# A feed-forward layer with per-batch channel mixing: float16 row-tiled mixing from step 3 on, a table of two positions written in step 1, and outputs made one step later

**Trace summary.** One profiled execution on the slowest core, in us unless ns is written; L12 is line 12 of the kernel. 1 busy time (PEld: TensorE's weight loads), 2 busy tenths in 40 slices (PEclk: granted clock), 3 DMA queues, 4 the chain that ended last, 5 costly groups with the idle time before them and its releaser, 6 DMA issues.

```text
span 163.6 us, 4275 instructions
## 1 busy us (share of the span) xinstructions
PE 152.2 (93%) x1350; PEld 88.1 (54%) x1350; DVE 126.2 (77%) x307; ACT 113.7 (70%) x302; POOL 84.8 (52%) x128
## 2 busy tenths in 40 slices
PE   6899997999879999999999999999999999999930
PEld 2687885657534556454645455454645454554510
DVE  6979999896755968868695959687786969596664
ACT  3976895936549777777868696877777786957260
POOL 3524666958328374654728182836556381806330
PEclk9999999999999999999999999999999999999997
DMA  5985007039260342617162433435161705330113
GB/s 161 308 189 200 8 6 256 2 140 357 111 207 4 123 166 81 210 36 262 32 194 80 149 123 138 151 96 192 58 231 36 252 20 172 121 144 8 66 64 128
DMA packets 12587, 21.61 MB, mean 132 GB/s; under 512 B 1849, under 2 KB 2842, under 8 KB 12570
## 3 DMA queue, kind: packets, MB, share of 16 engines
q1 hardware_dynamic: 11034, 18.81, 33.4%
q0 software_dynamic: 960, 1.67, 3.9%
q10 hardware_dynamic: 576, 0.92, 1.7%
HBM read 11.96 MB, written 9.44 MB: 131 GB/s over the span
## 4 chain that ended last, share of the span: by engine, by line
PE 74%; DVE 10%; DMA 6%; issue 3%; ACT 2%; POOL 1%; SPq 1%; DVEq 0%; POOLq 0%; ACTq 0%
PE z_ps L1164 7%; PE z_ps L1166 7%; PE z_ps L1158 7%; PE hz_ps L1158 7%; PE hz_ps L1164 7%; PE hz_ps L1166 7%; PE m_ps L1202 5%; PE m_ps L1204 4%; PE m_ps L1203 4%; PE hu_ps L1191 3%; PE hu_ps L1189 3%; PE hu_ps L1190 3%; PE hu_ps L1063 3%; PE hz_ps L1063 3%; DMA b_raw<-in_b_lora 3%
## 5 line engine op out<-in xcount | busy, mean ns | idle before, releaser
L474 POOL TENSOR_TENSOR resid<-z_sb,x_sb 128x512 f32<-128x512 f32 x32 | 40.6, 1286 | 52.1 <-DVE x_lo L896 42.2
L601 ACT ACTIVATE z_squares<-z_sb 128x512 f32<-128x512 f32 x32 | 20.3, 635 | 13.4 <-DVE z_sb L908 10.4
L429 POOL DMA_INDIRECT mix<-mix_table,index_now x24 | 23.4, 976 | 8.1 <-issue 3.4
L1164 PE MATMUL z_ps<-w_lo,ht_hi 128*128 128x512 f16 (+1 forms) x64 | 24.4, 381 | 0.0
L1158 PE MATMUL z_ps<-w_hi,ht_hi 128*128 128x512 f16 (+1 forms) x64 | 24.4, 380 | 0.0
L1166 PE MATMUL z_ps<-w_hi,ht_lo 128*128 128x512 f16 (+1 forms) x64 | 24.3, 380 | 0.0
L950 DVE SCALAR_TENSOR_TENSOR out_sb<-m_ps,gam,resid 128x512 f32<-128x512 f32 x31 | 23.0, 746 | 0.1
L1158 PE MATMUL hz_ps<-w_hi,ht_hi 128*128 128x512 f16 (+1 forms) x60 | 22.8, 380 | 0.0
L1166 PE MATMUL hz_ps<-w_hi,ht_lo 128*128 128x512 f16 (+1 forms) x60 | 22.8, 380 | 0.0
L1164 PE MATMUL hz_ps<-w_lo,ht_hi 128*128 128x512 f16 (+1 forms) x60 | 22.8, 380 | 0.0
L606 ACT ACTIVATE m_squares<-m_ps 128x512 f32<-128x512 f32 x32 | 19.0, 595 | 3.4 <-PE m_ps L1204 3.3
(11 more groups left out here) (164 smaller groups left out, 321.3 us busy)
## 6 DMA issues: line engine op xcount, KB each, us to landing
x_sb<-in_x SPq DMA_DIRECT2D x32, 256.0 KB, 2.9
out<-out_sb SPq DMA_DIRECT2D x31, 256.0 KB, 2.0
mix_table<-spread SPq DMA_DIRECT2D x4, 256.0 KB, 3.1
w_raw<-in_w_t ACTq DMA_DIRECT2D x3, 256.0 KB, 3.0
mix<-mix_table,index_now POOLq DMA_INDIRECT x24, 2.5
w_raw<-in_w_t SPq DMA_DIRECT2D x1, 256.0 KB, 4.9
a_raw<-in_a_t SPq DMA_DIRECT2D x1, 256.0 KB, 5.3
bias_all<-in_bias SPq DMA_DIRECT2D x1, 256.0 KB, 4.6
```

The lines of the kernel that those rows point to most:

```text
L429: nc.gpsimd.indirect_dma_start(out=mix16[par][j][:, :, :, :].rearrange("p h n c -> p (h n c)"), out_offset=None, in_=table16, in_offset=ba ...
L474: nc.gpsimd.tensor_tensor(resid[par][j][:, :], z_sb[j][:, :], x_sb[q][j][:, :], ALU.add)\
L601: nc.scalar.activation(z_squares[j][:, :], z_sb[j][:, :], ACT.Square, accum_out=sumsq[:, 0, j:j + 1]).then_inc(z_squared[j], 1)
L1164: nc.tensor.matmul(z_ps[j], h_hi[:, k, rows_j], wt_lo[:, k, :], start=False, stop=False)
```

**Timings so far.**

- median of 3 runs: 163.61 us (163.36 to 164.03)
- profiled execution: 165.43 us, span 163.6 us
- granted TensorE clock: 0.994 of full
- busy, share of the span: TensorE 93%, VectorE 77%, ScalarE 70%, GpSimd 52%
- TensorE busy in 24 to 28 us: 2.81 of 4.00 us
- TensorE busy in 44 to 48 us: 2.66 of 4.00 us
- TensorE busy in 52 to 150 us: all of it
- chain that ended last: TensorE 74%, VectorE 10%, DMA 6%
- gather into `mix16`, issue to landing: median 2.5 us (24 of them)

**Reference program.**

```python
h = einsum('bct,bcd->bdt', x, weights[cond])     # 128 x 32 x 512
z = einsum('bsd,od->bso', h, W) + b              # W: 512 x 512
u = einsum('bsd,edr->ebsr', h, A)                # 8 experts, rank 16: 128 columns in all
m = einsum('ebsr,ero,e->bso', u, B, p_scores)
gamma = minimum(0.5 * norm(z) / (norm(m) + 1e-6), 1.0)   # norms over the last axis
out = x + z + gamma * m
```

**Modification.** The constants move float16 mixing from step 4 to step 3 and let all steps but the last make their outputs in the following step. Because only two of the four positions of a tile meet in one 64-row mixing, the table keeps two positions instead of four, with rows half as long (128 float16 elements instead of 256). The table's high parts are made in step 1 as before, its low parts and its write move from step 2 to step 1, the split of `b` into float16 moves into step 2, and the first gathers from the table (for step 3) are issued in step 2 after the cast of the sums. The order of ScalarE's squares in steps 0 and 1 stays as it was.

```diff
@@ -20,8 +20,8 @@
 PAIRS = 2
 EPS = 1e-6
 FIRST_HALF = 2
-FIRST_MIX16 = 4
-FIRST_OUT_LATE = 3
+FIRST_MIX16 = 3
+FIRST_BIAS_LATE = 2
 X_SETS = 4
 X_DOWN = 2.0 ** -4
 ONE_BIT = 1 << 23
@@ -83,6 +83,8 @@
         b_lo = sb("b_lo", [P, O], F32R)
         p_col = sb("p_col", [P, 1])
         per_row = mix_rows.shape[0] // P
+        spots = nbatch // PAIRS
+        table_row = 2 * spots * chan
         w16_hi = sb("w16_hi", [P, K, O], F16)
         w16_lo = sb("w16_lo", [P, K, O], F16)
         a16_hi = sb("a16_hi", [P, K, R], F16)
@@ -115,15 +117,15 @@
         back = slots(sb, "back", 2, [P, 2, TILES])
         x16_hi = slots(sb, "x16_hi", TILES, [P, feat], F16)
         x16_lo = slots(sb, "x16_lo", TILES, [P, feat], F16)
-        mix16 = [slots(sb, f"mix16_{par}_", TILES, [P, 2, nbatch, chan], F16) for par in range(2)]
+        mix16 = [slots(sb, f"mix16_{par}_", TILES, [P, 2, spots, chan], F16) for par in range(2)]
         eps16_base = sb("eps16_base", [P, 1])
         r_rows = sb("r_rows", [P, TILES], I32)
-        block_size = per_row * 2 * P + chan
-        spread = sb("spread", [P, nbatch * block_size // 2])
+        block_size = per_row * table_row + chan
+        spread = sb("spread", [P, spots * block_size // 2])
         spread16 = spread[:, :].bitcast(F16)
-        spread_own = spread16.rearrange("p (n f) -> p n f", f=block_size)[:, :, 0:per_row * 2 * P]\
+        spread_own = spread16.rearrange("p (n f) -> p n f", f=block_size)[:, :, 0:per_row * table_row]\
             .rearrange("p n (i h m) -> p n i h m", i=per_row, h=2)
-        table16 = nc.dram_tensor("mix16_table", (nbatch * mix_rows.shape[0], 2 * P), F16).ap()
+        table16 = nc.dram_tensor("mix16_table", (spots * mix_rows.shape[0], table_row), F16).ap()
         spread_off = sb("spread_off", [P, 1], I32)
         mix_index16 = sb("mix_index16", [P, tiles], I32)
         scaled_row = slots(sb, "scaled_row", TILES, [P, chan])
@@ -325,7 +327,11 @@
 
         def out_late(s):
 
-            return not isinstance(s, int) or FIRST_OUT_LATE <= s < steps - 1
+            return not isinstance(s, int) or s < steps - 1
+
+        def bias_late(s):
+
+            return not isinstance(s, int) or s >= FIRST_BIAS_LATE
 
         def quads(eng, step):
 
@@ -347,6 +353,10 @@
             return ht[:, :, j * P:(j + 1) * P].rearrange("p k (a c) -> p a k c", a=PAIRS)
 
         pair_banks = [two[:, :, 0:O // PAIRS].rearrange("p a (k c) -> p a k c", k=K) for two in two_banks]
+
+        def gathers16(quad, q):
+
+            return 2 * quad + q // 2 - (1 if q % 2 != FIRST_MIX16 % 2 else 0)
 
         @block.sync
         def _(sp):
@@ -382,11 +392,11 @@
                         load_x(s + 2, (q + 2) % X_SETS, j)
                 if isinstance(s, int) and s == FIRST_MIX16 - 2:
                     sp.wait_ge(spread_hi_done, 1)
-                    sp.wait_ge(spread_lo_done, nbatch)
-                    for n in range(nbatch):
+                    sp.wait_ge(spread_lo_done, spots)
+                    for n in range(spots):
                         at = slice(n * mix_rows.shape[0], (n + 1) * mix_rows.shape[0])
                         sp.dma_start(table16[at, :].rearrange("(p i) d -> p (i d)", i=per_row),
-                                     spread16[:, n * per_row * 2 * P:(n + 1) * per_row * 2 * P])\
+                                     spread16[:, n * per_row * table_row:(n + 1) * per_row * table_row])\
                             .then_inc(table16_in, 16)
                 for j in range(TILES if has_next else TILES - 1):
                     sp.wait_ge(out_done[j], s + 1)
@@ -476,9 +486,13 @@
 
                 if has_after_next and mix_half(s):
                     for j in range(TILES):
-                        pool.wait_ge(mix16_in[par][j], 16 * (2 * quad + q // 2 - 1))
+                        pool.wait_ge(mix16_in[par][j], 16 * gathers16(quad, q))
                 if has_next and in_half(s + 1):
                     cast_sums(s)
+                if isinstance(s, int) and s == FIRST_MIX16 - 1:
+                    pool.wait_ge(table16_in, 16 * spots)
+                    for j in range(TILES):
+                        gather16(1 - par, j, index_now[1 - par][j][:, 0:1])
                 for j in range(TILES):
                     if has_next and not mix_half(s + 1):
                         spread_next(s, par, j)
@@ -496,9 +510,9 @@
                         pool.wait_ge(index_done[j], s + 1)
                 residual(1)
                 if has_after_next:
-                    if isinstance(s, int) and s == FIRST_MIX16 - 2:
-                        pool.wait_ge(table16_in, 16 * nbatch)
                     for j in range(TILES):
+                        if isinstance(s, int) and s == FIRST_MIX16 - 2:
+                            continue
                         if mix_half(s + 2):
                             gather16(par, j, index_now[par][j][:, 0:1])
                         else:
@@ -574,7 +588,7 @@
                 act.wait_ge(spread_zeroed, 1)
                 act.wait_ge(up_mix_done, 1)
                 nc.scalar.activation(spread_own[:, :, :, 0, 0:chan],
-                                     lines[:, :, :].unsqueeze(1).to_broadcast([P, nbatch, per_row, chan]),
+                                     lines[:, :, :].unsqueeze(1).to_broadcast([P, spots, per_row, chan]),
                                      ACT.Copy, scale=up_mix[:, 0:1]).then_inc(spread_hi_done, 1)
 
             def step(s, quad, q, has_next, has_after_next):
@@ -653,7 +667,7 @@
                     split_lines16()
                 if has_next:
                     split_ht(0, s + 1)
-                    if out_late(s):
+                    if bias_late(s):
                         square_m(0)
                         split_ht(1, s + 1)
                         square_z(1)
@@ -743,8 +757,8 @@
             dve.wait_ge(index_summed, 1)
             nc.vector.tensor_copy(mix_index[:, :], index_ps).then_inc(mix_index_done, 1)
             nc.vector.memset(ones_all[:, :], 1.0).then_inc(ones_all_set, 1)
-            nc.vector.tensor_scalar(spread_off[:, :], part_no[:, :], chan.bit_length() - 1,
-                                    mix_rows.shape[0].bit_length() - 1, ALU.logical_shift_right,
+            nc.vector.tensor_scalar(spread_off[:, :], part_no[:, :], chan * (spots - 1),
+                                    (mix_rows.shape[0] // chan).bit_length() - 1, ALU.bitwise_and,
                                     ALU.logical_shift_left).then_inc(spread_off_done, 1)
 
             def split_w(k):
@@ -964,10 +978,10 @@
                     sum_a()
                 if was is not None:
                     output(was, 0)
+                if isinstance(s, int) and s == 2:
+                    split_b16()
                 if has_next and in_half(s + 1):
                     next_scales(s, par)
-                if isinstance(s, int) and s == FIRST_MIX16 - 2:
-                    split_lines16()
                 if has_next and was is not None:
                     output(was, 1)
                 if isinstance(s, int) and s == 1:
@@ -998,20 +1012,13 @@
                     add_bias(1)
                     split_ht(0, s + 1)
                     if isinstance(s, int) and s == 1:
+                        split_lines16()
                         split_w16(K - 1)
                     if first:
                         fixed_scales()
                     split_ht(1, s + 1)
                     if first:
                         split_a16()
-                    if not out_late(s):
-                        dve.wait_ge(root_done, s + 1)
-                        recip_m(s, every, 1)
-                        gamma(s, every, 1)
-                        output(s, 0)
-                        if isinstance(s, int) and s == 1:
-                            split_b16()
-                        output(s, 1)
                 else:
                     dve.wait_ge(root_done, s + 2)
                     recip_m(s, slice(0, 1), 1)
@@ -1059,9 +1066,8 @@
                     for x16, part, nth in ((x16_hi, 0, 0), (x16_hi, 1, 1), (x16_lo, 0, 2)):
                         for a in range(PAIRS):
                             rows_a = slice(a * size, (a + 1) * size)
-                            own = slice(a * nbatch // PAIRS, (a + 1) * nbatch // PAIRS)
                             last = nc.tensor.matmul(two_banks[j][:, a, to_k], x16[j][rows_a, at],
-                                                    mix16[par][j][rows_a, part, own, :],
+                                                    mix16[par][j][rows_a, part, :, :],
                                                     start=(nth == 0), stop=(nth == 2))
                 last.then_inc(h_done[j], 1)
 
@@ -1208,7 +1214,7 @@
                     next_q = (q + 1) % X_SETS
                     next_quad = quad + (q + 1) // X_SETS
                     if mix_half(s + 1):
-                        mix_channels16(j, s + 1, 2 * next_quad + next_q // 2 - 1, 1 - par)
```

(1 more changed line is left out.)

**After the run.** The kernel now needs 0.86% less time.

| | before | after |
|---|---|---|
| median of 20 runs | 163.87 us (163.19 to 165.53) | 162.37 us (161.94 to 164.27) |
| ratio | | 0.9914, 95% interval 0.9889 to 0.9939 |
| the profiled execution, and its span | 165.43 us, 163.6 us | 164.2 us, 162.4 us |

The change makes the kernel 0.9% faster, 1.5 us by the medians, where 3 us were forecast.

The account below looks back on a forecast made before the run. The prediction took TensorE to set the time from step 2 on, so only its waits or longer work in the first four steps could pay. It summed 163.61 - 1.2 - 2.15 + 0.3 = 160.6 us, range 159.4 to 162.3 us.

Parts of the forecast that it names:

- The wait of 1.2 us before the mixing for step 2 goes: Step 1: TensorE's 1.2 us wait for GpSimd's tile mix goes, as VectorE's step 0 outputs move behind bias addition and scales.
- Step 3 loses 2.15 us: Mixing for step 3 to that for step 4: 11.09 us to 8.94 us; 1.3 us waiting for the cast, the rest float32 mixing.
- 0.3 us are lost to gathers that land late and to VectorE's two splits: Steps 1 to 3: 0.3 us charged for added splits and gathers; table write estimated at 3 us against 5.96 us.
- The sum: Whole kernel: 163.61 - 1.2 - 2.15 + 0.3 = 160.6 us, the end of the program not touched.
- The way to the other side: Step 3: smaller table also takes 6 us, gathers come 4.7 us late, TensorE waits, about 165 us; chance of slower 0.06.

**Why the prediction was wrong.**

The change is faster, as forecast, but by 1.5 us and not by 3. The forecast took off 1.2 us for a wait of TensorE before the mixing for step 2 and 2.15 us in step 3, and added 0.3 us. The step that failed is the 2.15 us: 1.3 us of it were a wait that the first profile of the kernel before shows and a second one does not. The main cause of what was measured: TensorE gets from the mixing for step 1 to that for step 2 1.12 us sooner, because a wait there is gone, and through step 3 0.88 us sooner, because it mixes in float16; in between 0.55 us are lost to VectorE's splits.

Of the three parts of the change the smaller table does most by itself: put alone into the kernel before, with nothing else of the change, it took 162.69 us against 165.01 us of before in the same batch, a ratio of 0.9871 (0.9821 to 0.9922), as much as the whole change brings (0.9914, 0.9889 to 0.9939) as far as these intervals can tell. In the traces it has 1.14 of the 1.45 us between the mixings for steps 1 and 4. The other two parts together bring little beside it, 0.6 us by the spans (160.5 us with the small table alone, 159.9 us with all), and neither brought anything without the other: with the late outputs alone, and the large table, the kernel took 170.05 us against 164.43 us, and with float16 mixing from step 3 on and the small table, but outputs at the end of their step, 164.38 us against the same. The late outputs with the small table, and float16 mixing from step 4 on as before, were not run.

Point by point, by two executions near the lowest time of either kernel (163.23 us before, 161.72 us after):

- *The wait of 1.2 us before the mixing for step 2 goes, because VectorE no longer makes both outputs of step 0 first.* The size was right: step 1 to 2 became 1.12 us shorter. The reason holds, but is not the only one. With the late outputs alone, the large table kept, the stretch went from 11.57 to 10.31 us and the wait was gone. With the small table alone the outputs stay where they were, and the same stretch still loses 1.03 us (10.54 us). What I had not seen: GpSimd zeroed the large image of the table for 1.88 us, and held a 128x2 operation of VectorE to its end, 1.20 us; with a memset of 0.57 us, over before that operation starts, it takes 0.17 us. Either cure alone takes the wait away, and both together (10.45 us) give no more than one.
- *Step 3 loses 2.15 us.* This is the step that failed. I took 1.3 us of it, a wait for the cast of the sums behind gathers that wait for the table, from one profiled execution of 165.43 us, and subtracted it from a median of 163.61 us. In an execution of 163.23 us the wait is not there at all: the same gathers came 4.58 us after the table's first issue instead of 5.96 us. There step 3 takes 9.82 us and not 11.19 us, and it falls to 8.94 us: 0.88 us, what mixing in float16 costs less, as forecast for that part. The profiled execution was 1.8 us over the median, more than the whole wait, so the wait could have been part of that excess; it was counted in full all the same. How often it comes is not known from two profiles.
- *0.3 us are lost to gathers that land late and to VectorE's two splits, put down as one charge and estimated from the gathers alone.* The gathers did not hold TensorE back: the first started 2.45 us after the table's first issue. The splits of the table and of `b` did, which with the first output stand ahead of the scales of step 3. From the mixing for step 2 to that for step 3 it takes 0.55 us longer than before, with TensorE waiting 0.5 us for the low part of `x`; without the two splits the stretch is 9.81 us, against 9.86 us before.
- *The sum.* -1.12 - 0.88 + 0.55 = -1.45 us, where I had -1.2 - 2.15 + 0.3. It agrees with the spans of the two executions (161.4 and 159.9 us) and with the medians (163.87 and 162.37 us); in a second batch the medians were 2.2 us apart (164.43 and 162.23 us).
- *The way to the other side* (the table takes 6 us and TensorE waits 4.7 us) did not come with this change. It came when the outputs were moved with the old table: the first gather came 7.6 us after the table's first issue, TensorE waited 4.7 us, and the kernel took 1.0341 of the time. That the two waits are the same is chance.

What stays open: how much of the spread of the kernel before (its medians in three batches were 163.87, 164.43 and 165.01 us) is the table's write. That the small table alone lowers the median by more (2.3 us) than the lowest time (0.8 us) speaks for it; that the kernel with the small table, float16 mixing from step 3 on and outputs at the end of their step still spread from 163.53 to 166.44 us speaks against it, and the longer executions were not all traced.

**What to carry to other kernels.**

A wait that hangs on a DMA's landing is a property of one execution until a second profile shows it; compare the profiled execution's own time with the median first, and where it is longer, do not subtract such a wait from the median before a second profile has shown it. When an instruction of two elements to a partition takes over a microsecond, look at what the other engine is doing, and not only at the order of the queue. When two changes can each take the same wait away, count it once. When work is moved off one path, price it again on the engine that takes it: here two splits in VectorE's queue gave back over half of what the faster mixing had won.

**What the runs showed of the hardware.**

- A GpSimd memset of 128x2112 float32 held a VectorE operation of 128x2 elements to its end in three executions: 1.37 and 1.20 us in the two profiles of before and 0.71 us with the late outputs alone, where it started later, against 0.17 us where the memset was over. Two splits of 128x128 took 1.66 us beside GpSimd's residual additions, where four had taken 1.39 us in the kernel before and two took 0.61 us with the small table alone, beside smaller GpSimd operations.
- After TensorE had stood still for 4.7 us, its granted clock read 0.50, that is 1.2 instead of 2.4 GHz, in the windows from 48 to 52 us; a 128x512 float16 matmul took 0.63 us there, against 0.38 us in the windows at 1.00. A wait of 1.3 us in the first profile of before left the granted clock at 1.00. The Trainium skill ("TensorE: Matmul & The Clock Gate", Part 1) names these two levels; the trace agrees.
- In the first profile of after the first eight mixing matmuls took 2.07 us, at the end of a wait of 0.5 us for `x`, against 1.13 us in the second one, while the granted clock read 1.00 in both. The record of the clock did not show this; the two executions differ by 2.5 us. A wait for `x` alone does not decide it: with the late outputs alone 0.8 us were waited there, and the eight took 1.16 us.
